# A decoder layer's causal attention: the shift first in each group of scores, the groups cut anew, one maxima tile moved

### What does this kernel compute?

```python
# _L0_attn_ref: 4 sequences of 512 rows, 16 heads of 64, all in float32
q = jnp.einsum('bse,hed->bhsd', x, Wq) + bq[None, :, None, :]     # k and v likewise
scores = jnp.einsum('bhsd,bhtd->bhst', q, k) / jnp.sqrt(jnp.float32(DH))
scores = jnp.where(causal[None, None, :, :], scores, -jnp.inf)
attn = jax.nn.softmax(scores, axis=-1)
out = jnp.einsum('bhst,bhtd->bhsd', attn, v)
...
return out @ Wo + bo
# the layer
x = _layernorm(x + _L0_attn_ref(x, ...))        # what the change touches
x = _layernorm(x + _L0_xattn_ref(x, ctx_1024, ctx_1024, ...))
x = _layernorm(x + _L0_ffn_ref(x, ...))
```

### What was edited?

In each group of scores the shift matmul now comes first (it starts the accumulation) and the three products follow; the wait for its rows moves to the group's head. Block 3 leaves the group of block 2 and joins that of block 1, behind it in the same banks: one shift matmul of 512 columns covers both, and the three products alternate between the two blocks. For this the last 128 entries of the row are copied once more, behind its end, by a further small DMA with a semaphore of its own. The exponentials are now 512, 1024 and 1024 columns wide (768, 768 and 1024 before), and `probs` is laid out to match. GpSimd masks block 3 in its second part, not in its first. For every unit but the first, the 128-column maxima tile (query block 0) of the next unit is computed between the second and third product of group 2; only query block 1's tile stays in the last step.

```diff
-        AT, STEP = (0, 1024, 1792, 1792 + 256), (512, 384, 384, 384)
-        GROUPS = (((2, 0), (3, 256)), ((1, 0),), ((0, 0),))
+        AT, STEP = (0, 1024, 2048, 1024 + 384), (512, 512, 256, 512)
+        GROUPS = (((2, 0),), ((1, 0), (3, 384)), ((0, 0),))
...
                 for i, at in FILLS[k]:
-                    n = (i + 1) * T
-                    for h in (0, 1):
-                        last = mm(mx[:, h, at:at + n], q_hi[HALF[h], v % 3, i * T:(i + 1) * T], k_hi[HALF[h], v % 3, 0:n],
-                                  start=True, stop=True)
+                    if i or not v:
+                        last = fill(v, i, at)
                 last.then_inc(max_done, 1)
+
+            def fill(v, i, at):
+                n = (i + 1) * T
+                for h in (0, 1):
+                    last = mm(mx[:, h, at:at + n], q_hi[HALF[h], v % 3, i * T:(i + 1) * T], k_hi[HALF[h], v % 3, 0:n],
+                              start=True, stop=True)
+                return last
...
-                for j, at in GROUPS[g]:
-                    ks, n = slice(j * T, (j + 1) * T), S - j * T
-                    for c, (k, q) in enumerate(((k_hi, q_hi), (k_hi, q_lo), (k_lo, q_hi))):
+                j, n = GROUPS[g][0][0], sum(S - j * T for j, _ in GROUPS[g])
+                for i in NEEDS[g]:
+                    pe.wait_ge(rows_in[i][v % 2], rows_of(v))
+                if g == 1:
+                    pe.wait_ge(again_in[v % 2], 16 * (v // 2 + 1))
+                for h in (0, 1):
+                    mm(st[:, h, 0:n], ones_r[HALF[h], :], shift[HALF[h], v % 2, j * T:j * T + n], start=True, stop=False)
+                for c, (k, q) in enumerate(((k_hi, q_hi), (k_hi, q_lo), (k_lo, q_hi))):
+                    for j, at in GROUPS[g]:
                         for h in (0, 1):
-                            mm(st[:, h, at:at + n], k[HALF[h], par, ks], q[HALF[h], par, j * T:S],
-                               start=(c == 0), stop=False)
-                    if (j, at) == GROUPS[g][0]:
-                        for i in NEEDS[g]:
-                            pe.wait_ge(rows_in[i][v % 2], rows_of(v))
-                    for h in (0, 1):
-                        last = mm(st[:, h, at:at + n], ones_r[HALF[h], :], shift[HALF[h], v % 2, j * T:S],
-                                  start=False, stop=True)
+                            last = mm(st[:, h, at:at + S - j * T], k[HALF[h], par, j * T:(j + 1) * T],
+                                      q[HALF[h], par, j * T:S], start=False,
+                                      stop=(c == 2 and (j, at) == GROUPS[g][-1]))
+                    if g == 2 and c == 1 and has(v + 1):
+                        pe.wait_ge(max_out, NT * (v + 1) + 2)
+                        fill(v + 1, 0, 256)
                 last.then_inc(st_done, 1)
...
                 if part == 0:
-                    causal(heads(2, 0, T), [[0, 2]])
-                    causal(heads(3, 0, T), [[0, 2]]).then_inc(masked, 1)
+                    causal(heads(2, 0, T), [[0, 2]]).then_inc(masked, 1)
                     return
                 if part == 1:
+                    causal(heads(3, 0, T), [[0, 2]])
                     causal(heads(1, 0, T), [[0, 2]]).then_inc(masked, 1)
...
+                    if i == 2:
+                        sp.wait_ge(rows_in[3][v % 2], rows_of(v))
+                        rows = shift[0:D + 1:D, v % 2, :].bitcast(f32)
+                        sp.dma_start(rows[:, S:S + T], rows[:, S - T:S]).then_inc(again_in[v % 2], 16)
```

More of the change, by code:

```diff
@@ L60, in self_attention @@
         neg_max = sb("neg_max", [128, 2, 2, NT], f32r)
-        shift = sb("shift", [128, 2, S], f32r)
+        shift = sb("shift", [128, 2, S + T], f32r)
         probs = sb("probs", [128, 2, 2560])
@@ L83, in self_attention @@
         q_done, k_done, v_done = sem("q_done"), sem("k_done"), sem("v_done")
+        again_in = [sem(f"again_in{n}") for n in (0, 1)]
         rows_in = [[sem(f"rows_in{i}_{n}") for n in (0, 1)] for i in range(NT)]
@@ L500, in sum_keys @@
                 heads = lambda j, lo, hi: p[:, AT[j]:AT[j] + 2 * STEP[j]].rearrange(
-                    "p (h s) -> p h s", h=2)[:, :, lo:hi] if j < 3 else p[:, AT[2]:AT[2] + 2 * STEP[2]].rearrange(
-                    "p (h s) -> p h s", h=2)[:, :, 256 + lo:256 + hi]
+                    "p (h s) -> p h s", h=2)[:, :, lo:hi] if j < 3 else p[:, AT[1]:AT[1] + 2 * STEP[1]].rearrange(
+                    "p (h s) -> p h s", h=2)[:, :, 384 + lo:384 + hi]
                 pool.wait_ge(exp_out, 3 * u + part + 1)
                 if part == 0:
-                    causal(heads(2, 0, T), [[0, 2]])
-                    causal(heads(3, 0, T), [[0, 2]]).then_inc(masked, 1)
+                    causal(heads(2, 0, T), [[0, 2]]).then_inc(masked, 1)
                     return
                 if part == 1:
+                    causal(heads(3, 0, T), [[0, 2]])
                     causal(heads(1, 0, T), [[0, 2]]).then_inc(masked, 1)
@@ L513, in sum_keys @@
                     nc.gpsimd.tensor_tensor(acc[:, :, T:], heads(1, T, 3 * T), heads(2, 0, 2 * T), ALU.add).then_inc(added, 1)
+                    pool.wait_ge(masked, 3 * u + 2)
                     pool.wait_ge(added, 4 * u + 1)
```

### What did one profiled run look like?

How to read it: one execution, slowest core, us unless ns; L and a number is a source line. 1 busy time by engine, 2 the same in 40 slices (tenths; PEclk the granted TensorE clock), 3 DMA queues, 4 the chain that set the end, 5 groups by cost and what they waited for, 6 DMA issues and landing times.

```text
span 406.4 us, 11334 instructions
## 1 busy us (share of the span) xinstructions
PE 370.1 (91%) x4338; PEld 270.5 (67%) x4338; DVE 281.9 (69%) x924; ACT 241.2 (59%) x384; POOL 278.6 (69%) x370
## 2 busy tenths in 40 slices
PE   3789999999999999999999998899999999997831
PEld 1587667776777677776777675777877765543310
DVE  0656877777777677777777778774327546689796
ACT  2347666676767666676667665465130456788941
POOL 3469989787788877788878888578756503033775
PEclk9989999999999999999999999899999999999965
DMA  7003112111123211111111111110100000000001
GB/s 274 11 2 74 16 31 43 29 22 18 18 33 81 53 16 18 28 15 15 15 29 15 15 16 17 16 23 8 27 1 15 2 2 0 2 2 2 27 27 52
DMA packets 46693, 11.24 MB, mean 28 GB/s; under 512 B 39344, under 2 KB 45360, under 8 KB 46512
## 3 DMA queue, kind: packets, MB, share of 16 engines
q1 hardware_dynamic: 46640, 10.52, 13.7%
HBM read 5.12 MB, written 1.05 MB: 15 GB/s over the span
## 4 chain that ended last, share of the span: by engine, by line
PE 77%; DVE 12%; ACT 4%; issue 3%; DMA 2%; SPq 0%; POOLq 0%; POOL 0%; DVEq 0%; ACTq 0%
PE banks L190 15%; PE banks L157 15%; PE banks L234 11%; PE banks L747 7%; PE banks L211 5%; PE banks L163 5%; PE banks L141 4%; PE banks L791 3%; PE banks L804 3%; DVE unused L380 2%; PE banks L770 2%; PE banks L175 2%; PE banks L727 1%; PE banks L177 1%; DVE top L1049 1%
## 5 line engine op out<-in xcount | busy, mean ns | idle before, releaser
L380 DVE CUSTOM_DVE_ANT_0 unused<-banks,neg_mask 128x512 bf16<-128x512 f32 (+3 forms) x256 | 112.6, 487 | 44.7 <-PE banks L141 44.5
L306 ACT ACTIVATE probs<-banks 128x768 f32<-128x768 f32 (+1 forms) x96 | 84.8, 883 | 65.8 <-PE banks L163 65.7
L190 PE MATMUL banks<-probs,v_nat 128*32 128x512 f32 (+3 forms) x1024 | 74.7, 433 | 0.0
L474 POOL TENSOR_SCALAR_AFFINE_SELECT probs<-probs 128x256 f32<-128x256 f32 x128 | 50.7, 408 | 23.4 <-ACT probs L306 23.2
L495 POOL TENSOR_TENSOR attn_t<-attn_t,r_neg 128x512 f32<-128x512 f32 x32 | 41.2, 1288 | 34.1 <-DMA r_neg<-r_neg 34.0
L190 PEld LDWEIGHTS banks<-probs,v_nat 128*32 128x32 f32 x1024 | 34.4, 110 | 38.1 <-issue 32.1
L946 POOL TENSOR_TENSOR rstd<-var_e,halves 128x4 f32<-128x4 f32 (+1 forms) x16 | 14.3, 896 | 56.5 <-DVE var_e L1023 56.3
L157 PE MATMUL banks<-q_hi,k_hi 64*128 64x256 f32 (+3 forms) x256 | 44.0, 336 | 1.6 <-ACT probs L306 1.6
L389 DVE SCALAR_TENSOR_TENSOR q_lo<-banks,bias_qk,q_hi 128x512 fp32r<-128x512 f32 x32 | 24.0, 751 | 30.0 <-ACT q_hi L333 30.0
L163 PE MATMUL banks<-shift,ones_r 64*128 64x256 f32 (+3 forms) x256 | 42.4, 322 | 1.9 <-DMA shift<-neg_max 1.9
L157 PE MATMUL banks<-q_lo,k_hi 64*128 64x256 f32 (+3 forms) x256 | 42.1, 321 | 0.0
(11 more groups left out here) (128 smaller groups left out, 852.8 us busy)
## 6 DMA issues: line engine op xcount, KB each, us to landing
shift<-neg_max SPq DMA_DIRECT2D x256, 0.5 KB, 2.0
r_neg<-r_neg SPq DMA_DIRECT2D x64, 64.0 KB, 2.0
attn_t<-w_qkv SPq DMA_DIRECT2D x1, 1344.0 KB, 7.2
attn_t<-xT SPq DMA_DIRECT2D x4, 256.0 KB, 7.4
x_s<-x_nat SPq DMA_DIRECT2D x1, 1024.0 KB, 6.5
wo_s<-wo SPq DMA_DIRECT2D x1, 512.0 KB, 4.0
out<-y_out SPq DMA_DIRECT2D x2, 256.0 KB, 2.0
out<-y_out SPq DMA_DIRECT2D x4, 128.0 KB, 1.7
```

Of the source, the lines that this page charges most:

```text
L190: last = mm(o_ps[QUARTER[2 * part + h], j * T:S], v_nat[:, v // 2 % 2, j, v % 2, h * D + part * Q:h * D + (part + 1) * Q], p_of(v, j, h, 0 ...
L306: nc.scalar.activation(probs[:, v % 2, AT[j]:AT[j] + 2 * n].rearrange("p (h s) -> p h s", h=2), st[:, :, 0:n], ACT.Exp, scale=D ** -0.5).t ...
L380: last = V.tensor_tensor_reduce(out=unused[:, h, at:at + n], in0=mx[:, h, at:at + n], in1=neg_mask[:, S - n:S], scale=-1.0, scalar=3.0e38, ...
L474: return nc.gpsimd.affine_select(out=blk, in_=blk, compare_op=ALU.is_ge, fill=0.0, base=0, pattern=pattern + [[1, T]], channel_multiplier=-1)
```

### What were the times without the change?

| what | before |
|---|---|
| time, median of 3 runs | 409.98 us (405.79 to 411.45) |
| time of the profiled execution | 408.58 us |
| span of its profile | 406.4 us |
| TensorE matmul busy | 370.1 us (91%) |
| TensorE weight load busy | 270.5 us (67%) |
| VectorE busy | 281.9 us (69%) |
| ScalarE busy | 241.2 us (59%) |
| GpSimd busy | 278.6 us (69%) |
| chain that ended last: TensorE, VectorE, ScalarE | 77%, 12%, 4% |
| of it lines 157 (scores), 163 (shift), 141 (maxima) | 15%, 5%, 4% |

### What happened to the run time?

Slower: a run takes 1.7% more time than it did.

The kernel became slower: 415.13 us (median of 4 runs, 413.57 to 415.57), against 409.10 us for the kernel before on the same chip (median of 4 runs); the ratio is 1.0173 with a 95% interval of 1.0134 to 1.0211. The profiled execution took 415.26 us.

The account below looks back on a forecast made before the run. TensorE was taken as the bound (busy 370.1 of 406.4 us); 0.2 us gained per unit against a 0.05 to 0.15 us stall was put at 2 to 6 us over 31 units, taken as 4: 406 us, range 400.5 to 411.5.

Parts of the forecast that it names:

- The shift at the head is free, since its rows have long landed: Head of each score group: moving the shift there costs nothing, as the rows' own DMA wait is 0.8 us, once.
- Four narrow pairs at 0.39 us become 0.24 us, because the wide pairs hide their weight loads: Block 3's four 128-column pairs, moved from group 0 among pairs of 384 columns: 0.15 us a unit goes.
- The moved maxima tile gives 0.05 us a unit: The 128-column maxima tile, moved amid group 2's products: may give about 0.05 us more, an estimate.
- ScalarE's longer exponential stalls TensorE by 0.05 to 0.15 us a unit: Group 1's exponential grows from 0.81 to 1.02 us, ending at 221.77 us; TensorE stalls 0.05 to 0.15 us before group 2.
- Net gain 0.05 to 0.2 us a unit, 2 to 6 us in all: Attention units: narrow-pair and tile gains less ScalarE's stall, 0.05 to 0.2 us in each of 31 units; 4 us taken.
- The copy of the row should have landed in time: DMA queue: the extra copy of the last row should have landed before group 1.
- The worst case of 414 us: Attention units: alternation hides nothing (0.11 us per narrow pair stays), the stall reaches 0.15 us or more; about 414 us.

### Why was the prediction wrong?

The prediction was 406 us, slightly faster; the kernel took 415.13 us against 409.10 us before. The main cause has two parts of about the same size. **First, with the shift at the head of a group TensorE waits for the DMA that brings the row maxima**: with that alone put into the kernel before, it took 411.56 us against 408.11 us, though its regular unit kept its 8.15 us. TensorE's waits for rows within the first 300 us are 1.9 us in the kernel before, 4.8 us in the change and 3.8 to 6.2 us in all seven kernels that open with the shift. Some of them take the place of other waits; all waits together grew by 3.0 us in the change, of 7.1 us by which its profiled execution grew. **Second, the new grouping and the moved maxima tile make the regular unit longer**, 8.27 us instead of 8.14 us, which is 3.4 us over 26 units. Of those 0.13 us, 0.10 are TensorE waiting for group 1's longer exponential: with block 3 left out of that exponential, which brings it back to 768 columns, the unit took 8.17 us.

Step by step:

- *The shift at the head is free, since its rows have long landed.* This step failed, and it failed on its window: the waits were read from 60 to 300 us, where there was one of 0.8 us. The start of the program, where the second one lay, was not in it. And even that one wait counted against the step: it showed that rows can be late beside a big load, and the three products (about 0.36 us) that ran ahead of the shift covered a part of such a delay. A row's DMA takes 2.0 us from issue to landing in the median and up to 5.0 us in the change. The Trainium skill states in "DMA: Bandwidth & Descriptors", section "Anatomy of one DMA — SWDGE (gpsimd) path", for DMAs that GpSimd issues, a fixed cost of about 2.0 us whatever the size, most of it the receipt of the write. These rows are issued by SyncE, and their median is that figure too.
- *Four narrow pairs at 0.39 us become 0.24 us, because the wide pairs hide their weight loads.* This failed. In the change group 0 and its tile are 0.44 us shorter, but group 1 and its tile 0.38 us longer; the 0.06 us between them go with one narrow pair fewer, as one shift covers both blocks. With the two blocks in turn and not alternating, the unit took the same 8.27 us. A narrow pair costs some 0.11 us wherever it stands, but not all of it shows at once. The pair behind the narrow tile in group 2 starts only 0.06 us later (220.22 to 220.28 us), and the one behind that 0.28 us later, where 0.23 is usual. The weights for the pair behind the narrow one are loaded from the narrow one's own start on, and the load after that starts 0.11 us later (220.22 and 220.33 us). The mistake was to see a first narrow pair at 0.06 us and to conclude that a wide neighbour hides the load on both sides: the loads behind the narrow pair stay exposed. The Trainium skill says in "TensorE: Matmul & The Clock Gate", section "LDWEIGHTS (loading the stationary operand)", that a load's time goes by its columns, about P/1.2 ns: for 128 columns an estimate of 107 ns. The spacing of 0.11 us agrees; a load's own row in these traces lasts longer, 0.19 us.
- *The moved maxima tile gives 0.05 us a unit.* The sign was wrong for the same reason: amid block 0's scores it takes 0.06 us itself and lengthens the next step by 0.05 us, and it saves only 0.06 us where it stood. With the tile put back, the unit fell from 8.27 to 8.23 us.
- *ScalarE's longer exponential stalls TensorE by 0.05 to 0.15 us a unit.* Right, mechanism and size: 0.10 us, by the exponential without block 3.
- *Net gain 0.05 to 0.2 us a unit, 2 to 6 us in all.* The sum does not come out: a gain of 0.2 us less a stall of 0.05 to 0.15 us is 0.05 to 0.15 us a unit, 1.6 to 4.7 us over 31 units. By its own terms the forecast stood somewhat too low, but by far less than the miss.
- *The copy of the row should have landed in time.* In the regular unit it had. At group 1's shift, which waits for the copy, the change has one wait of 0.5 us whose end the profile puts down to nothing; such waits sum to 0.5 to 1.2 us in the four kernels with the copy, and none of the four without has one. Beside the 1 MB load the copy held up the rows behind it in the queue: that unit's period is 10.37 to 10.94 us in the four kernels with the copy and 8.75 to 9.25 us in the four without. But without the copy the kernel took 415.61 us, so its part in the total is not shown.
- *The worst case of 414 us.* It named two of the three things that happened (nothing hidden, and the stall), and left the third, the rows, out. The range ended at 411.5 us.

What stays open is how the shift alone comes to 3.45 us. In the one trace of that kernel the waits grew by 1.9 us and the span by 3.3 us; 1.1 us of the difference are a longer stretch at 1.2 GHz in one late unit, and nothing shows that the shift brings it about. Other executions differ in the clock too: of the nine of the kernel before that ran beside it, three had a mean granted clock of 0.979 and took 405.8 to 406.1 us, and six had 0.970 to 0.975 and took 407.6 to 408.8 us, while all six with the shift at the head had 0.971 or 0.972. Against the median of those six, 408.4 us, the shift still costs 3.2 us. With the grouping undone but the shift still at the head and the tile moved, the kernel took 411.43 us, about what the shift alone costs, so the rest of the loss went with the grouping and its copy, as far as the intervals of about 0.3 to 0.6% can tell.

### What carries over to other kernels?

An operand that comes late by nature (here a row that goes through VectorE and a 2 us DMA) belongs at the end of its accumulation group; ask of any reordering what it used to cover, and look at the start of the program and at the units with big loads, not only at the steady stretch. To price narrow matmuls, read the starts of the *two* instructions behind a narrow one: the first came after 0.06 us here, and the second 0.05 us late. And when work moves between groups that share a PSUM buffer, follow the reader: an engine that is busy for 58% can still end last where the buffer is handed over.

### What did the runs show that I had not expected?

TensorE's granted clock falls to 0.50, that is 1.2 GHz, for about 3.4 us near the start in all eight traces (in one of them twice), but not at the same place: from 20.3 to 23.7 us in the kernel before, where idle stretches lie just ahead, and from 27.9 to 31.3 us with the shift at the head alone, behind an idle stretch of 2.1 us. Another such stretch begins during or just behind a wait of 3.1 to 3.6 us late in the attention units; it lasts 3.4 us in six traces and 6.8 us in the two others, with the shift alone and without the copy. The mean granted clock is 0.97 in the kernel before and with the shift alone, and hides this: the same 64 matmuls near the start took 4.97 us at a mean clock of 1.00 and 6.39 us at 0.76. This shifts single units by more than a us and makes one trace a poor measure of any one unit.
